# One early-fusion layer on one core: loads issued by GpSimd, a second layernorm applied by ScalarE, a fused gate product with odd gates on GpSimd

## The chip, the core and the metric

The kernel runs on one core of one Trainium2 chip. The metric is the device time of one execution in microseconds (us). TensorE multiplies matrices; VectorE, ScalarE and GpSimd work on tiles of 128 partitions; SyncE only issues DMAs. The profile's names are PE, DVE, ACT, POOL and SP.

## The reference

`x` is (8, 512, 256, 4) and `txt` (8, 128, 256), all in fp32.

```python
h = einsum('bhid,oi,od->bho', x, weighted_sum, weight)   # (8, 512, 256)
h = concatenate([h, txt], axis=1)                        # 640 tokens a batch
h = h + attention(layernorm(h))      # 16 heads of 64, biases, softmax
h = h + ffn(layernorm(h))

def ffn(x):            # hidden size 768, weights rounded to 4 bits in blocks of 32
    x = act_qdq(x)     # round to 16 bits with ONE scale: max |x| over the whole tensor / 32767
    up = act_qdq(x @ lpbq_dequant(w_up).T)
    gate = act_qdq(x @ lpbq_dequant(w_gate).T)
    sig = fixed_qdq_u16(sigmoid(gate))
    gate = act_qdq(gate * sig)
    o = act_qdq(gate * up)
    return o @ lpbq_dequant(w_down).T
```

Each `act_qdq` needs a maximum over all batches before the first element can be rounded. These maxima cut the feed-forward part into stages that can't overlap.

## The kernel before

**Numbers.** Products that must be exact are made from pairs of fp16 values, a high and a low half, in three passes. A "low part" is the instruction that subtracts the high half from the fp32 value.

**Start (until about 181 us).** TensorE reduces `x` to tokens, tile by tile (`tok(b, i)`, L482, 32 tiles of 128 tokens, PSUM banks 0 to 3). ScalarE copies each into `h_all` (`copy_h`, L826). ScalarE's queue first issues all weight loads: four for attention, three for the feed-forward part, biases, and eight for the text rows (L813 to L821). VectorE takes the maxima of the weights (L1062 to L1073), GpSimd joins them across partitions (L402), VectorE rounds the feed-forward weights to 4 bits (L1091 to L1094) and then forms the low halves of the four attention weights (L1100). TensorE turns the feed-forward weights in six halves between tokens (`turn_ffn`), ScalarE takes their high halves (L861), VectorE their low halves (L1113). After the sixth half TensorE waits for its low half. Only then come the statistics of the first layernorm for batches 0, 1, ... (`stats1`: moments L1173, a guess and three Newton steps on 5 elements), applied by ScalarE (`normalise1`, L831), turned by TensorE (`turn_x`, L496, in three parts through banks 6, 7 and again 6, so that the third part waits for the low part of the first), and split by ScalarE (L838) and VectorE (`low_x`, L1212). GpSimd adds the output bias and stores h (`store_tokens`, L409, L411).

**Attention (181 to 1579 us).** 64 slots of about 22 us, one for a pair of heads of a batch: slot S is b = S // 8, s = S % 8. In each of five steps p, each engine follows an order that is written out (`pe_slot`, `act_slot`, `dve_slot`): scores (L570), a second score product for the row maxima (L547) that VectorE reduces (`maximum`, L1236), exponentials (L870), values (L584), row sums on GpSimd (L448). TensorE may not write the next scores for the maxima until VectorE has reduced the last. From batch 1 on, the second layernorm of the batch before is worked in between: moments in s = 2 and 3, Newton steps in s = 4 and at (5, 0) and (5, 1) (`next_step`, L1141 to L1143), then `normalise2` on VectorE at (5, 2), (5, 3) and (5, 4) (L1164) and the maximum of the result at (6, 1) (L1296). TensorE turns the rows from (5, 4) to (7, 3), and SyncE stores h2 when all five tiles are normalised. The last batch does this after the last slot with nothing beside it.

**Feed-forward.** 48 units (batch b, sixth f of the hidden size) of 128 x 640. The gate stage projects the gate (L788); ScalarE copies a unit out of PSUM (L1004), VectorE takes its maximum (L1471). VectorE also quantises the next batch's input: int16 (L1460), high half (L1463), low half (L1465). TensorE can be three units ahead of the copies. The up stage then does per unit: ScalarE copies up (L1004), quantises the gate (`gq`, L1022), takes the sigmoid (`sg`, L1024); GpSimd rounds it to uint16 (`sq`, L463); VectorE multiplies (L1495), takes the maximum of up (L1497) and of the product (L1499); SyncE writes up to DRAM from one of three buffers. The product stage reads up back in 30 chunks of 1024, two in a loop: ScalarE quantises both factors (L1031, L1033), VectorE multiplies and takes the maximum (L1515, L1519). The down stage quantises the result and projects it (L802). Between the stages, `tensor_max` joins a maximum across partitions: VectorE reduces, GpSimd runs `partition_all_reduce` (`all_max`, L454), and VectorE computes the scale (`quant_scale`).

## Time and profile before

| | us |
|---|---|
| three runs | 1987.76, 1989.08, 1992.7 (median 1989.08) |
| the profiled execution | 1984.87, its span 1983.1 |
| busy in the span | TensorE 1756.9, VectorE 1321.1, ScalarE 1146.6, GpSimd 1041.3 |

The span is what the profile covers; 1.77 us of the execution lie around it. The granted TensorE clock was 0.963 of full speed over the span. In the profile a row such as `[9.01 <-ACT h_all L826]` says that the engine was idle for 9.01 us before the instruction and that a ScalarE instruction of line 826 ended it. "issue" as a releaser is time in which the engine waited for nothing that the profile shows.

### The profile page before, as it was taken

How to read it: one execution, taken by the hardware profiler on the slowest of the kernel's cores; microseconds unless marked ns; L12 is line 12 of the kernel's file. 1: busy time of each engine (PE TensorE's matmuls, PEld its weight loads, DVE VectorE, ACT ScalarE, POOL GpSimd, SP SyncE). 2: the span in 40 equal slices, each digit the busy share in tenths (PEclk: the TensorE clock that was granted, in tenths of full speed). 3: DMA queues.
4: the chain of work that ended last, by engine and by line, in shares of the span. 5: the costliest groups of instructions: out<-in, count | busy, mean ns of one | idle time of the engine just before them, and what ended most of it. 6: DMA issues, size and time to landing. Idle time of an engine off the chain costs nothing.

```text
span 1983.1 us, 39626 instructions
## 1 busy us (share of the span) xinstructions
PE 1756.9 (89%) x14812; PEld 1018.5 (51%) x14812; DVE 1321.1 (67%) x2009; ACT 1146.6 (58%) x1785; POOL 1041.3 (53%) x717
## 2 busy tenths in 40 slices
PE   6998899999999999999999999999999879782079
PEld 5775444554554455455545545554554457541068
DVE  4696555567556755765675576567557566798976
ACT  0455566566656665666666666566666524797900
POOL 0044677666767666776666676667667600231000
PEclk8999999999999999999999999999999989896589
DMA  7340001000100100010010001001100100234623
GB/s 282 135 157 33 28 15 29 22 15 15 42 21 15 42 15 22 15 42 15 22 42 15 15 22 41 15 15 35 29 15 15 48 14 0 106 152 155 214 93 127
DMA packets 75552, 106.49 MB, mean 54 GB/s; under 512 B 26368, under 2 KB 50816, under 8 KB 75392
## 3 DMA queue, kind: packets, MB, share of 16 engines
q1 hardware_dynamic: 63280, 86.08, 13.5%
q10 hardware_dynamic: 10704, 12.99, 1.9%
q0 software_dynamic: 1408, 5.24, 0.8%
q8 instruction: 106, 1.74, 0.4%
q14 instruction: 54, 0.44, 0.1%
HBM read 72.17 MB, written 31.78 MB: 52 GB/s over the span
## 4 chain that ended last, share of the span: by engine, by line
PE 66%; issue 13%; ACT 10%; DVE 8%; ACTq 2%; POOL 1%; DMA 0%; SPq 0%; POOLq 0%; DVEq 0%
PE ps L570 16%; PE ps L584 15%; PE ps L526 10%; PE ps L604 5%; PE ps L613 5%; ACT probs L870 5%; PE ps L802 4%; PE ps L547 4%; PE ps L482 3%; ACT gq L1022 2%; PE ps L595 2%; DVE nmax L1236 2%; POOL psum_p L448 1%; ACT ubuf L1004 1%; PE ps L536 1%
## 5 line engine op out<-in xcount | busy, mean ns | idle before, releaser
L870 ACT ACTIVATE probs<-ps,sc 128x640 f32<-128x640 f32 x640 | 507.9, 794 | 502.6 <-PE ps L570 497.5
L1236 DVE TENSOR_REDUCE nmax<-ps 128x2 f32<-128x640 f32 x640 | 525.7, 821 | 334.0 <-PE ps L547 329.0
L448 POOL TENSOR_TENSOR psum_p<-psum_p,probs 128x640 f32<-128x640 f32 x384 | 614.0, 1599 | 242.3 <-ACT probs L870 227.1
L584 PE MATMUL ps<-probs,v_part 128*64 128x320 f32 x2560 | 415.7, 445 | 0.0
L448 POOL TENSOR_TENSOR psum_p<-probs 128x640 f32<-128x640 f32 x128 | 200.1, 1564 | 189.9 <-ACT probs L870 189.9
L584 PEld LDWEIGHTS ps<-probs,v_part 128*64 128x64 f32 x2560 | 155.3, 136 | 161.2 <-issue 75.7
L547 PE MATMUL ps<-KH,QH 64*128 64x320 f16 x1280 | 193.7, 299 | 28.1 <-DVE nmax L1236 27.7
L570 PE MATMUL ps<-QH,KL 64*128 64x320 f16 x1280 | 191.9, 297 | 0.0
L570 PE MATMUL ps<-QH,dk_hi 64*128 64x320 f16 x1024 | 159.0, 307 | 17.7 <-ACT probs L870 13.6
L570 PEld LDWEIGHTS ps<-QH,dk_hi 64*128 64x128 f16 x1024 | 49.1, 92 | 218.4 <-ACT probs L870 120.8
L802 PE MATMUL ps<-down_hi,oh 128*128 128x256 f16 x240 | 66.4, 277 | 100.5 <-DVE ol L1535 100.5
L570 PE MATMUL ps<-QL,dk_hi 64*128 64x320 f16 x1024 | 153.6, 297 | 0.0
L482 PE MATMUL ps<-w,xbuf 128*128 128x256 f32 x512 | 118.9, 390 | 20.5 <-DVE w L1053 9.7
L604 PE MATMUL ps<-wv_hi,X 128*128 128x256 f16 x640 | 120.8, 273 | 0.2 <-DVE X L1212 0.2
L482 PEld LDWEIGHTS ps<-w,xbuf 128*128 128x128 f32 x512 | 98.8, 196 | 35.1 <-DVE w L1053 9.7
L547 PEld LDWEIGHTS ps<-KH,QH 64*128 64x128 f16 x1280 | 63.2, 94 | 82.7 <-DVE nmax L1236 49.7
L454 POOL PARTITION_ALL_REDUCE sc<-sc x4 | 1.5, 367 | 196.3 <-DVE sc L1433 189.4
L526 PE MATMUL ps<-X,wq_hi 128*128 128x320 f16 x512 | 92.3, 303 | 0.0
L1224 DVE SCALAR_TENSOR_TENSOR QL<-ps,b_scaled,QH 128x640 f16<-128x640 f32 x64 | 56.5, 883 | 52.9 <-ACT QH L877 52.9
L526 PE MATMUL ps<-X,wk_hi 128*128 128x320 f16 x512 | 91.8, 302 | 0.0
L788 PE MATMUL ps<-X,up_hi 128*128 x384 | 70.2, 306 | 21.4 <-ACT ubuf L1004 21.4
L1264 DVE TENSOR_TENSOR o_norm<-o_raw,inv_all 128x640 f32<-128x640 f32 x63 | 86.2, 1368 | 4.0 <-DMA inv_all<-inv_scratch 4.0
(212 smaller groups left out, 3359.8 us busy)
## 6 DMA issues: line engine op xcount, KB each, us to landing
inv_all<-inv_scratch SPq DMA_DIRECT2D x126, 160.0 KB, 3.0
xbuf<-x_t SPq DMA_DIRECT2D x32, 512.0 KB, 3.5
u_scratch<-ubuf SPq DMA_DIRECT2D x48, 320.0 KB, 2.2
uin<-u_scratch SPq DMA_DIRECT2D x30, 512.0 KB, 3.4
h_scratch<-h_all POOLq DMA_DIRECT2D x8, 640.0 KB, 3.9
h<-h_scratch SPq DMA_DIRECT2D x8, 640.0 KB, 4.3
h_scratch<-h SPq DMA_DIRECT2D x8, 640.0 KB, 4.0
hin<-h_scratch SPq DMA_DIRECT2D x10, 512.0 KB, 4.9
```

Source lines behind the costliest of these rows:

```text
L448: pool.tensor_tensor(dst, src, probs[:, N % RING, :, :], ALU.add).then_inc(sum_done, 1)
L482: last = mm(ps[:, bank, 0:D], xbuf[i][:, k, d, :], w2[:, k, d, :], start=n == 0, stop=n == KT * DC - 1)
L526: last = mm(proj[:, half, 0:HT], lhs(wt, part), rhs(xp, part, half), start=n < 2, stop=n >= 10)
L547: last = mm(peak[:, h, :], QH[S % SETS][rows, t * 128:(t + 1) * 128], KH[S % SETS][rows, half * HT:(half + 1) * HT], start=True, stop=True)
L570: last = mm(score[:, h, :], lhs[rows, :], rhs[rows, :], start=j == 0 and n == 0, stop=n == len(passes) - 1, skip_group_check=j > 0)
L584: last = mm(av[64 * h:64 * h + 64, :], v_part[S // 2 % 2][:, j, c:c + 64], probs[:, N % RING, h, :], start=j == 0, stop=j == TT - 1)
L604: last = mm(small[:, (j % 2) * 256:(j % 2) * 256 + 256], X[:, at_x:at_x + 128], wt[:, k, c * 256:(c + 1) * 256], start=n == 0, stop=n == 5)
L613: last = mm(small[:, 0:D], ot[:, p, i * 128:(i + 1) * 128], wt[:, p, :], start=n == 0, stop=n == 11)
L802: last = mm(ps[:, 4 * k + j, 0:D], ot[k][:, f, j * 128:(j + 1) * 128], wt[:, f * D:(f + 1) * D], start=m == 0, stop=m == 3 * FT - 1)
L870: fn(probs[:, N % RING, :, :], score, ACT.Exp, scale=S_SCORE).then_inc(prob_ready, 1)
L1236: v.tensor_reduce(nmax[:, S % 2, 2 * t:2 * t + 2, half], peak, op=ALU.max, axis=AX.X, negate=True).then_inc(top_free, 1)
L1264: v.tensor_tensor(two(o_norm[:, :]), two(o_raw[S % 2][:, :]), inv_all[:, :, :], ALU.mult).then_inc(o_normed, 1)
```

## The change

- **Loads.** GpSimd issues the three feed-forward weights, the biases and the text rows, once `x_loaded[1]` is there and ahead of everything else that it does; ScalarE issues only the four attention weights.
- **Start.** VectorE interleaves the low halves of attention and feed-forward weights with the first two batches' statistics. ScalarE normalises batch 0 between the fifth and the sixth half, and its wait for `w_lo_ready` stands two batches later. For b < 4 the third part of `turn_x` goes through bank 2.
- **Second layernorm.** VectorE makes the five shifts (`rows2`), ScalarE applies them at (5, 2), (6, 0) and (6, 2); the maximum is at (7, 3). The same holds for the last batch after the slots.
- **Gate stage.** ScalarE makes int16 and high half of batches 1 to 7 and VectorE only the low half, behind the unit f = 3. VectorE takes a second, signed maximum of each gate unit: 36 in this stage, 4 while GpSimd joins the maximum, 8 in the next stage.
- **Up stage.** One VectorE instruction forms the product and its (negated) maximum; the greatest product on the other side is computed from the greatest gate. GpSimd quantises the gate of odd units. `gq` has three buffers. The loops over units are written out. ScalarE waits for the gate scale ahead of the first copy.
- **Exchanges.** The joins for the up stage and the product stage go through TensorE and PSUM (`spread_tops`); `all_max(2)` and `all_max(3)` are gone.
- **Product stage.** Three chunks in a loop with three buffers; GpSimd quantises the third chunk of up.

The core of the diff (declarations, most removed lines and parts that repeat a pattern are left out; the indentation is cut by two steps):

```diff
         @block.gpsimd
         def _(pool):
+    pool.wait_ge(x_loaded[1], 16)
+    for i, w in enumerate((w_up, w_gate, w_down)):
+        pool.dma_start(ffn_raw[i][:, :].rearrange("p (k n) -> p k n", k=(FT, FT, KT)[i]), w.rearrange("(k p) n -> p k n", p=128)).then_inc(ffn_w_loaded, 16)
+    for i, bias in enumerate((bq, bk, bv)):
+        pool.dma_start(b_raw[:, i, :], bias).then_inc(bias_loaded, 16)
+    pool.dma_start(bo_row[:, :], bo.unsqueeze(0).to_broadcast([128, D])).then_inc(bias_loaded, 16)
+    for b in range(B):
+        pool.dma_start(h_all[:, b * TT + TT - 1, :], txt[b]).then_inc(txt_loaded, 16)
     pool.memset(ident[:, :], 0.0).then_inc(const_ready, 1)
...
+    unit_g = lambda n: G[:, n % FT, n // FT * T:n // FT * T + T]
+
+    def gate_quantised(n):
+        if n >= 3:
+            pool.wait_ge(p_ready, n - 2)
+        pool.tensor_scalar(gq[n % 3][:, :], unit_g(n), S_GM, 1.0, ALU.mult, ALU.mult).then_inc(odd_gq_ready, 1)
+
+    def sigmoid_quantised(n):
+        pool.wait_ge(sg_ready, n + 1)
+        if n >= 2:
+            pool.wait_ge(p_ready, n - 1)
+        pool.tensor_scalar(sq[n % 2][:, :], sg[n % 2][:, :], 65536.0, 1.0, ALU.mult, ALU.mult).then_inc(sq_ready, 1)
+
+    pool.wait_ge(scales_ready, 2)
+    for n in range(UNITS):
+        if n % 2 == 0:
+            gate_quantised(n + 1)
+        sigmoid_quantised(n)
+        if n == 20:
+            pool.wait_ge(gtop_ready, 1)
+            pool.tensor_scalar(gq_top[:, :], gtop[:, :], S_GM, 1.0, ALU.mult, ALU.mult).then_inc(gq_top_ready, 1)
+        if n == 24:
+            pool.wait_ge(sg_top_ready, 1)
+            pool.tensor_scalar(sq_top[:, :], sg_top[:, :], 65536.0, 1.0, ALU.mult, ALU.mult).then_inc(sq_top_ready, 1)
+    pool.wait_ge(scales_ready, 3)
+    for c in range(NG // 3):
+        pool.wait_ge(u_loaded[2], 16 * (c + 1))
+        pool.wait_ge(t_ready, 3 * c + 3)
+        pool.tensor_scalar(uq[2][:, :], uin[2][:, :], S_UM, 1.0, ALU.mult, ALU.mult).then_inc(uq_ready[2], 1)
...
-        bank, tiles = ((6, (0, 1)), (7, (2, 3)), (6, (4,)))[part]
+        bank, tiles = ((6, (0, 1)), (7, (2, 3)), (2 if b < 4 else 6, (4,)))[part]
         if part == 1:
             pe.wait_ge(small_free, v_uses)
-        if b or part == 2:
-            pe.wait_ge(x_lo_ready, 3 * b + (0, -1, 1)[part])
+        if b:
+            pe.wait_ge(x_lo_ready, 3 * b + ((-2, -1, 0) if b < 4 else (-2, -1, 1) if b == 4 else (0, -1, 1))[part])
         pe.wait_ge(xn_ready, TT * b + tiles[-1] + 1)
...
                                 m += 1
                 last.then_inc(unit_done, 1)
     pe.wait_ge(unit_copied, 3 + 2 * UNITS)
+
+    def spread_tops(k, n):
+
+        pe.wait_ge(red_ready, k + 1)
+        for i in range(n):
+            last = nc.tensor.transpose(ps[0:1, 4 + k, i * 128:(i + 1) * 128], sc[:, 30 + i:31 + i], ident[:, :])
+        last.then_inc(tops_turned, 1)
+        pe.wait_ge(tops_reduced, k - 1)
+        mm(ps[:, 4 + k, 256:256 + n], ident[0:1, 0:1].to_broadcast([1, 128]), top_row[0:1, 0:n], start=True, stop=True).then_inc(tops_spread, 1)
+
+    spread_tops(2, 2)
+    spread_tops(3, 1)
     with pe.Fori(0, ND // 2) as c:
         for k in range(2):
...
                 src = ps[:, bank + m, 0:384].rearrange("p (f n) -> p f n", n=128)
             fn(dst, src, ACT.Copy, scale=wmul[:, 4 + w:5 + w]).then_inc(ffn_hi_ready, 1)
-    act.wait_ge(w_lo_ready, 4)
+        if n == 4:
+            normalise1(0)
     def exponentials(N):
         act.wait_ge(score_ready, N + 1)
...
             dst = X32[:, b * (XB // 2):b * (XB // 2) + KT * T].rearrange("p (k t) -> p k t", k=KT)[:, :, i * 128:(i + 1) * 128]
             fn(dst, small[:, 0:D].rearrange("p (k t) -> p k t", k=KT), ACT.Copy).then_inc(small_free, 1)
+    def normalise2(b, tiles):
+        act.wait_ge(row2_ready, b + 1)
+        for j in tiles:
+            fn(xn2[:, j, :], h2[:, j, :], ACT.Identity, bias=nmr2[:, j:j + 1], scale=rs[:, 0, j:j + 1]).then_inc(xn2_ready, 1)
+
     def act_slot(S):
+        b, s = divmod(S, PAIRS)
...
                 normalise1(LATE)
+            if b and (s, p) in ((5, 2), (6, 0), (6, 2)):
+                normalise2(b - 1, {(5, 2): (0, 1), (6, 0): (2,), (6, 2): (3, 4)}[s, p])
     def tokens_pair(b, t, first=lambda: None):
...
+    for n in range(UNITS):
+        b, f = divmod(n, FT)
+        if f == 1 and b + 1 < B:
+            act.wait_ge(xl_ready, b + 1)
+            fn(xq[:, :], X32[:, (b + 1) * (XB // 2):(b + 1) * (XB // 2) + KT * T], ACT.Copy, scale=S_XI).then_inc(xq_chain, 1)
+        if f == 2 and b + 1 < B:
+            act.wait_ge(xq_chain, b + 2)
+            fn(X[:, (b + 1) * XB:(b + 1) * XB + KT * T], xq[:, :], ACT.Copy).then_inc(xh_ready, 1)
+        copy_unit(n, f, G[:, f, b * T:(b + 1) * T])
     fn(warm[:, :], ones[:, 0:1], ACT.Sigmoid)
...
+            act.wait_ge(u_stored[f % 3], 16 * (n // 3))
+            act.wait_ge(u_max, n - 2)
+        copy_unit(UNITS + n, f, ubuf[f % 3][:, :])
+        if n % 2 == 0:
+            if n >= 3:
+                act.wait_ge(p_ready, n - 2)
+            fn(gq[n % 3][:, :], G[:, f, n // FT * T:n // FT * T + T], ACT.Copy, scale=S_GM).then_inc(gq_ready, 1)
+            act.wait_ge(gq_ready, n // 2 + 1)
+        else:
+            act.wait_ge(odd_gq_ready, n // 2 + 1)
+        if n >= 2:
+            act.wait_ge(sq_ready, n - 1)
+        fn(sg[n % 2][:, :], gq[n % 3][:, :], ACT.Sigmoid, scale=S_G).then_inc(sg_ready, 1)
+        if n == 22:
+            act.wait_ge(gq_top_ready, 1)
+            fn(sg_top[:, :], gq_top[:, :], ACT.Sigmoid, scale=S_G).then_inc(sg_top_ready, 1)
     act.wait_ge(scales_ready, 3)
...
+    with act.Fori(0, NG // 3) as c:
+        for k in range(3):
+            act.wait_ge(t_ready, 3 * c + k + 1)
+            fn(tq[k][:, :], Gf[:, bass.ds(c * 3 * GC + k * GC, GC)], ACT.Copy, scale=S_TM).then_inc(tq_ready, 1)
+            if k < 2:
+                act.wait_ge(u_loaded[k], 16 * (c + 1))
+                fn(uq[k][:, :], uin[k][:, :], ACT.Copy, scale=S_UM).then_inc(uq_ready[k], 1)
     od = out.rearrange("b (j p) d -> (b j) p d", p=128)
     with act.Fori(0, ND // 2) as c:
...
+    def rows2(b):
...
         if (s, p) in ((5, 0), (5, 1)):
             next_step(link2[b])
-        if s == 5 and p >= 2:
-            normalise2(b, ((0, 1), (2,), (3, 4))[p - 2])
-        if (s, p) == (6, 1):
+        if (s, p) == (5, 1):
+            rows2(b)
+        if (s, p) == (7, 3):
             maximum2(b)
     def late_norm(s, p):
...
                 late_norm(s, p)
     dve.wait_ge(txt_loaded, 16 * B)
...
+    attn_low(0)
+    ffn_low(0)
+    moments1(0)
+    guess1(0)
+    ffn_low(1)
+    for n in range(3):
+        steps1(0, n)
+    rows1(0)
+    ffn_low(2)
+    attn_low(1)
+    ffn_low(3)
+    moments1(1)
+    guess1(1)
+    ffn_low(4)
+    for n in range(3):
+        steps1(1, n)
+    rows1(1)
+    ffn_low(5)
+    attn_low(2)
+    attn_low(3)
...
+    rows2(B - 1)
     maximum2(B - 1)
     scale_link = Ready(dve, scale_chain)
...
+    def tensor_max(k, parts, between=lambda: None):
         for n, p in enumerate(parts):
             ins = v.tensor_reduce(sc[:, 30 + n:31 + n], p, op=ALU.max, axis=AX.X)
             if n < len(parts) - 1:
                 scale_link(ins, wait=False)
         ins.then_inc(red_ready, 1)
+        between()
+        if k >= 2:
+            m = len(parts)
+            dve.wait_ge(tops_turned, k - 1)
+            v.tensor_reduce(top_row[0:1, 0:m], ps[0:1, 4 + k, 0:128 * m].rearrange("p (m n) -> p m n", n=128), op=ALU.max, axis=AX.X).then_inc(tops_reduced, 1)
+            dve.wait_ge(tops_spread, k - 1)
+            return [ps[:, 4 + k, 256 + n:257 + n] for n in range(m)]
         dve.wait_ge(red_done, k + 1)
         return [sc[:, 18 + 2 * k + n:19 + 2 * k + n] for n in range(len(parts))]
...
+        v.tensor_tensor(part(b, 1), xq[:, :], part(b, 0), ALU.subtract).then_inc(xl_ready, 1)
+
+    unit_g = lambda n: G[:, n % FT, n // FT * T:n // FT * T + T]
+
+    def gate_max(n):
+        dve.wait_ge(unit_copied, 3 + n + 1)
+        v.tensor_reduce(gmax[:, n:n + 1], unit_g(n), op=ALU.max, axis=AX.X, apply_absolute_value=True).then_inc(g_max, 1)
+
+    def gate_top(n):
+        v.tensor_reduce(gpos[:, n:n + 1], unit_g(n), op=ALU.max, axis=AX.X).then_inc(g_pos, 1)
+
+    TOPS = 36
     dve.wait_ge(h2_stored, 16 * B)
...
+    v.tensor_scalar(xq[:, :], X32[:, 0:KT * T], S_XI, None, ALU.mult).then_inc(xq_chain, 1)
+    dve.wait_ge(xq_chain, 1)
+    v.tensor_copy(part(0, 0), xq[:, :]).then_inc(xh_ready, 1)
+    low_of_x(0)
+    for n in range(UNITS):
+        b, f = divmod(n, FT)
+        gate_max(n)
+        if n < TOPS:
+            gate_top(n)
+        if f == 3 and b + 1 < B:
+            low_of_x(b + 1)
     dve.wait_ge(g_max, UNITS)
...
+    top, = tensor_max(1, [gmax[:, :]], lambda: [gate_top(n) for n in range(TOPS, TOPS + 4)])
     scale_link(v.scalar_tensor_tensor(S_RED, pow2[:, 5:6], 1.0 / W_SCALE, S_X, ALU.mult, ALU.mult))
     quant_scale(top, S_RED, S_G, S_GM).then_inc(scales_ready, 1)
...
+    for n in range(UNITS):
+        dve.wait_ge(sq_ready, n + 1)
+        v.tensor_tensor_reduce(out=unit_g(n), in0=gq[n % 3][:, :], in1=sq[n % 2][:, :], scale=-1.0, scalar=0.0, op0=ALU.mult, op1=ALU.max,
+                               accum_out=pmax[:, n:n + 1]).then_inc(p_ready, 1)
+        dve.wait_ge(unit_copied, 3 + UNITS + n + 1)
+        v.tensor_reduce(umax[:, n:n + 1], ubuf[n % 3][:, :], op=ALU.max, axis=AX.X, apply_absolute_value=True).then_inc(u_max, 1)
+        if TOPS + 4 + n < UNITS:
+            gate_top(TOPS + 4 + n)
+        if n == 12:
+            dve.wait_ge(g_pos, UNITS)
+            v.tensor_reduce(gtop[:, :], gpos[:, :], op=ALU.max, axis=AX.X).then_inc(gtop_ready, 1)
+        if n == 30:
+            dve.wait_ge(sq_top_ready, 1)
+            v.tensor_tensor(pmax[:, UNITS:UNITS + 1], gq_top[:, :], sq_top[:, :], ALU.mult).then_inc(p_max, 1)
+    dve.wait_ge(p_max, 1)
+    dve.wait_ge(p_ready, UNITS)
+    dve.wait_ge(u_max, UNITS)
     u_top, p_top = tensor_max(2, [umax[:, :], pmax[:, :]])
     scale_link(v.scalar_tensor_tensor(S_RED, pow2[:, 4:5], 1.0 / W_SCALE, S_X, ALU.mult, ALU.mult))
     scale_link(quant_scale(u_top, S_RED, S_U, S_UM))
     scale_link(v.tensor_scalar(S_RED, S_G, 1.0 / 65536, None, ALU.mult))
...
+    quant_scale(p_top, S_RED, S_T, S_TM, -1.0).then_inc(scales_ready, 1)
+
+
+    dve.sem_inc(t_ready, 3)
+    with dve.Fori(0, NG // 3) as c:
+        for k in range(3):
+            dve.wait_ge(tq_ready, 3 * c + k + 1)
+            dve.wait_ge(uq_ready[k], c + 1)
+            v.tensor_tensor(Gf[:, bass.ds(c * 3 * GC + k * GC, GC)], tq[k][:, :], uq[k][:, :], ALU.mult).then_inc(t_ready, 1)
+        for k in range(3):
+            dve.wait_ge(t_ready, 3 * c + k + 4)
+            v.tensor_reduce(omax[:, bass.ds(c * 3 + k, 1)], Gf[:, bass.ds(c * 3 * GC + k * GC, GC)], op=ALU.max, axis=AX.X, apply_absolute_value=True).then_inc(t_max, 1)
     dve.wait_ge(t_max, NG)
     top, = tensor_max(3, [omax[:, :]])
     scale_link(v.tensor_scalar(S_RED, S_T, S_U, None, ALU.mult))
...
```

## Rows read from the trace of the kernel before

**Rows 1.** Stages: length, busy PE, PEld, DVE, ACT, POOL (instructions), clock, DMA
```profile
91.40:181.00 89.60, 77.06 (x434) 59.98 (x435) 74.25 (x225) 42.15 (x86) 31.07 (x18) 0.98 0.33 112
181.00:1579.00 1398.00, 1342.25 (x12046) 701.33 (x12047) 885.42 (x1319) 873.94 (x1402) 971.87 (x639) 1.00 0.08 24
...
1607.80:1690.20 82.40, 82.37 (x590) 58.72 (x591) 52.97 (x70) 34.64 (x49) 0.00 (x0) 0.97 0.00 0
...
1703.60:1807.80 104.20, 77.67 (x504) 47.42 (x504) 104.17 (x144) 98.56 (x137) 33.31 (x46) 0.93 0.39 148
...
1814.40:1890.70 76.30, 0.00 (x0) 0.00 (x0) 69.29 (x60) 65.94 (x60) 0.00 (x0) 0.50 0.63 199
```

**Rows 2.** Timeline, start: start us, us, engine, instruction, [idle <-releaser]
```profile
11.39 0.54 POOL L398 TENSOR_SCALAR_AFFINE_SELECT ident<-ident 128x128 f32<-128x128 f32 x2 [10.30 <-issue]
...
33.53 1.28 ACT L826 ACT_TABLE_LOAD   x1 [33.53 <-issue]
...
35.35 33.04 PE L482 MATMUL ps<-w,xbuf 128*128 128x256 f32 x144 [9.01 <-ACT h_all L826]
36.34 0.18 DVE L1066 TENSOR_REDUCE bmax<-b_raw 128x3 f32<-128x24 f32 x1 [6.53 <-DMA bo_row<-bo]
...
91.45 3.72 PE L482 MATMUL ps<-w,xbuf 128*128 128x256 f32 x16 [1.85 <-DVE down_lo L1113]
...
102.44 1.19 POOL L411 DMA_DIRECT2D h_scratch<-h_all  x1 [0.32 <-POOL h_all L409]
```

**Rows 3.** Busy us by stretch, columns as in rows 1, first loads
```profile
10.00:36.00 26.00, 16.99 (x66) 14.16 (x66) 9.22 (x7) 2.46 (x5) 0.54 (x2) 0.86 1.04 376
```

**Rows 4.** TensorE's waits, 91 to 128 us: total, times, longest
```profile
PE ps L496 <- DVE X L1212: 3.5, 2, 2.0
```

**Rows 5.** TensorE's waits from 639.6 to 668.6 us, sixth slot of a batch
```profile
PE ps L547 <- DVE nmax L1236: 2.1, 2, 1.2
```

**Rows 6.** VectorE's timeline in that slot
```profile
649.35 1.45 DVE L1143 SCALAR_TENSOR_TENSOR rs<-rs 128x5 f32<-128x5 f32 x1
...
660.67 3.05 DVE L1164 TENSOR_SCALAR xn<-h,bn,rs 128x256 f32<-128x256 f32 x2
```

**Rows 7.** Groups of the run: busy us, mean ns; last, timeline
```profile
L831 ACT ACTIVATE xn<-h_all,rs 128x256 f32<-128x256 f32 x40 | 20.4, 589 | 5.8 <-DVE rs L1199 5.8
...
L1100 DVE SCALAR_TENSOR_TENSOR wq_lo<-wq_raw,wmul,wq_hi 128x2048 f16<-128x2048 f32 x1 | 2.4, 2352 | 0.0
...
1599.95 1.70 DVE L1164 TENSOR_SCALAR xn<-h,bn,rs 128x256 f32<-128x256 f32 x5
```

**Rows 8.** Groups from 1704 to 1804 us: busy us, mean ns | idle before
```profile
L1024 ACT ACTIVATE sg<-gq,sc 128x640 f32<-128x640 int16 x46 | 38.1, 828 | 1.5
L1022 ACT ACTIVATE gq<-G,sc 128x640 int16 x46 | 37.7, 819 | 6.7 <-DVE G L1495 6.6
...
L1495 DVE TENSOR_TENSOR G<-gq,sq 128x640 int16 x46 | 37.2, 809 | 0.0
...
L463 POOL TENSOR_SCALAR sq<-sg 128x640 uint16<-128x640 f32 x46 | 33.3, 724 | 68.6 <-ACT sg L1024 43.5 <-DVE G L1495 25.1
```

**Rows 9.** Timelines at the up stage's start and at the exchanges behind
```profile
1693.39 0.83 ACT L1024 ACTIVATE sg<-gq,sc 128x640 f32<-128x640 int16 x1
...
1701.39 1.42 POOL L463 TENSOR_SCALAR sq<-sg 128x640 uint16<-128x640 f32 x2 [10.55 <-issue]
1702.33 1.15 DVE L1495 TENSOR_TENSOR G<-gq,sq 128x640 int16 x1 [10.42 <-POOL sq L463]
...
1811.67 0.37 POOL L454 PARTITION_ALL_REDUCE sc<-sc  x1 [6.96 <-issue]
1812.08 0.16 DVE L1503 SCALAR_TENSOR_TENSOR sc<-pow,sc 128x1 f32<-128x1 f32 x1 [3.97 <-POOL sc L454]
...
1891.39 0.21 DVE L1522 TENSOR_SCALAR sc<-sc 128x1 f32<-128x1 f32 x1 [0.50 <-POOL sc L454]
```

**Rows 10.** Instructions of line 454: ns min/median/max, first and last start
```profile
L454 POOLq MODIFY_POOL_CONFIG  x4: 7/11/12, 1579.9 to 1804.7; - x4
```

179 lines of the change are left out of this document (51 added, 128 removed).

## The prediction

> **What bounds the kernel now.** I read the busy time by stage first, because the stages have different limits [rows 1]. The 64 attention slots take 1398 us of the span of 1983.1, with TensorE busy for 1342.25: only 56 us there are not TensorE. The projection of the gate is TensorE's too (82.37 of 82.4). The stage that projects "up" and forms the gate product is not: in 104.2 us VectorE is busy for 104.17 (144 instructions, 0.72 us each, three per unit, so 2.17 us a unit for 46 units), ScalarE for 98.56, GpSimd for 33.31, TensorE for 77.67. The stage that multiplies gate by up has VectorE busy for 69.29 of 76.3 (60 instructions, 1.15 us each), ScalarE for 65.94. The start has its own trouble. The timeline [rows 2] shows ScalarE's first instruction at 33.53, since it was issuing loads until then, and TensorE idle for 9.01 us until ScalarE emptied a bank. VectorE waited until 36.34 for the last of the loads that it needs. From 91.4 to 181 TensorE is idle for 12.5 us.
>
> **1. The start.** The feed-forward weights, biases and text rows leave ScalarE's queue for GpSimd's. ScalarE then has four loads to issue and can copy from about 12 us, so TensorE's hole of 9.01 us closes: its next nine token tiles (33.04 us) end at 59.4 instead of 68.4. VectorE's chain does not move by as much. The DMA engines are full from 10 to 36 us at 376 GB/s [rows 3], the bytes are the same, and TensorE now asks for more x tiles meanwhile. So its loads still end at about 36 us, and with three queues in rotation the attention weights can come later than before: between 0 and 5 us late. From 68.4 the six turned weight halves and the tokens between them took TensorE 21.2 us (to 91.45 less the wait of 1.85, [rows 2]), so it is through at 80.6. VectorE has dequantised by 59.2 as before; between two pairs of low halves it now has 2.4 to 3 us of first statistics, in gaps of 3, and the sixth pair is done at about 82; with loads 5 us late, at 87. TensorE takes up tokens there instead of at 91.45 [rows 2], and the first normalised rows are ready by then. Behind it the waits for VectorE's low parts, 3.5 us until 128 us [rows 4], fall with the third bank. But VectorE is then itself busy for 9 of 10 us, with periods of about 9.7 us a batch, so little is gained on top. That gives 10 to 15 us; I take 12.
>
> GpSimd's new queue: 15 loads, each issued in at most 1.19 us (the store of 640 rows, [rows 2]), end about 25 us if nothing holds them. Only then come its identities and the first all-reduce. The first affine select sat behind 10.30 us of "issue" [rows 2] and a change of instruction kind costs 6.96 us later [rows 9], so the all-reduce is ready at about 42, just when VectorE wants it (42.17 before). If the queue is held up by transfers, as ScalarE's was (its loads were issued until 33.5), it is some 7 us late; then the step gives 5. Bounds: 4 to 15 us gained.
>
> **2. Second layernorm on ScalarE, 7 batches in the slots.** TensorE's waits around it are the same in every batch [rows 5]: 2.1 us for VectorE's maxima in two places. Of these, 1.2 come from the Newton step, which stays; 0.9 come from two normalisations that took 3.05 us together [rows 6]. That part goes. In its place VectorE gets one instruction of 5 elements behind the Newton step, and such ones took up to 1.45 there [rows 6]; between that and nothing I take 0.6. ScalarE's five at 0.589 each [rows 7] lie in places where it idles 1 to 2 us for TensorE. So -0.3 a batch, -2 in all; bounds -6 (all 0.9 goes, no price) and +3.
>
> **3. Last batch and entry of the feed-forward.** No cover here: five on ScalarE, 2.9 us at 0.589, against 1.70 on VectorE [rows 7], and the maximum, the store of h2 and the first quantisation all come behind them: +1.1.
>
> **4. Gate projection.** ScalarE takes two thirds of the quantisation (about 2.8 us a batch beside six copies of 0.70, in a batch of 9.8): hidden. VectorE gets 36 more reductions at 0.73: 12 a batch and the low part are 9.5 us of 9.8. The low part of the next batch now stands behind the fourth maximum and its twin, 3.2 us after TensorE's fourth unit (a copy, two reductions, the low part), and TensorE has two units, 3.3 us, left: +0.2 in each of six batches, and somewhat more at first. +1.5, bounds 0 and +4. Four more reductions (2.9 us) stand before the gate scale, but behind the request to GpSimd; GpSimd's change of kind (step 5) covers them.
>
> **5. Up stage.** Per unit, from rows of [rows 8]: ScalarE had a copy, the gate at 0.819 and the sigmoid at 0.828, 46 of each in 100 us (2.18 a unit, with some overlap of neighbours); half of the gate's, 0.75 with its overlap, goes to GpSimd and leaves 1.80. VectorE had three instructions of 0.72; the product and its maximum become one, priced from 0.81 (a product alone) to 1.54 (the pair, at the distance of 0.73 in which two follow each other); I take 0.9, as it also writes a maximum. Its floor is 0.83 + 0.73 = 1.56. GpSimd has 1.5 at 0.724 = 1.09. What joins them is the access to SBUF: the one product that met a GpSimd instruction took 1.15 instead of 0.81, ending 0.68 after GpSimd's two (1701.39 and 1.42) [rows 9]. The old order had the two never overlap. Now GpSimd has three instructions in two units, and VectorE's reductions can cover two of them; the third (0.72) adds to VectorE's pair of units: (2 x 1.56 + 0.72)/2 = 1.92. The first eight units carry another reduction of gate (2.31 each). So 8 x 2.31 + 40 x 1.92 = 95.3 us. The Trainium skill ("GPSIMD Engine Reference", "Key points") has GpSimd contend with VectorE's instructions that have two SBUF inputs; the trace agrees with its 1.15, and without that rule the sum would be 7 us less.
>
> It starts earlier, too. In [rows 9] GpSimd's first product-side instruction began at 1701.39, 7.2 us after its input (1694.22): the change of kind stands there behind a wait. With a single wait it stands ahead of it, as at 1579.9, when the slots end, ahead of an all-reduce whose input is there only some 23 us later [rows 10], so I start it behind the all-reduce, at 1690.8, and have the first product at 1699.3. If it stays behind the wait, +3.6. From 1699.3, 95.3 us end at 1794.6, against 1807.8: -13. Bounds: -20 (1.80 a unit) and -3 (the fused one costs its pair).
>
> **6. Maxima across partitions.** The exchange for u and p took 3.97 us with its change of kind [rows 9]. Two turns on TensorE, a short reduction, one matmul and four handovers are some 1.7: -2.3. The third exchange took 0.5 [rows 9] without a change, so there the new way costs +1.
>
> **7. Product stage.** ScalarE loses a third of the u part and is no longer beside the limit. VectorE has 30 x 2 x 1.14 = 68.4 and one gap in three chunks instead of in two: 76.3 becomes about 74. -2.5, bounds -4 and 0. GpSimd's third chunk runs in VectorE's three reductions.
>
> **Sum.** -12 - 2 + 1.1 + 1.5 - 13 - 2.3 + 1 - 2.5 = -28. The profiled execution took 1984.87 (span 1983.1 and 1.8 around it), so 1956.7; the median of the runs, 1989.08, is 4.2 above it and gives 1961. I say 1959.
>
> **Rivals.**
> *GpSimd's queue at the start is late (0.20).* For: its 10.30 us behind "issue", the full DMA engines. Against: the estimate above just fits. Step 1 gives 5: 1966.
> *The fused instruction costs its pair (0.17).* VectorE stays at 2.2 a unit; only the earlier start is left of step 5, -4: 1968. For: nothing in the trace shows this instruction. Against: a fused multiply-subtract on 2048 elements took 2352 ns [rows 7], no more for an element than the plain product. The Trainium skill ("Vector Engine (DVE) Microarchitecture Reference", "Points that are easy to get wrong") says that a fused two-tensor form with two SBUF sources that are not bf16 runs at half rate for lack of a port for the accumulator. By it this rival holds; the row of 2352 ns speaks against, though it has no accumulator.
> *Slower than before (0.04).* The same instruction at 1.54, and strictly exclusive with GpSimd's 1.09, with handovers 0.3: 2.9 a unit, 139 us where 108.5 lie between 1699.3 and 1807.8, so +31 in place of -13: 2003. It decides from 2.6 us a unit on, where it eats the 15 us of the other steps.
> *Everything hides (0.18).* 1.80 a unit (-20) and 15 at the start: 1949.
> The forecast itself has 0.41.
>
> **Numbers.** About 0.3% (6 us) is what a measurement of this kernel can tell from no change. The range 1943 to 1978 holds the forecast, the first two rivals and most of the fourth; some 0.15 lie outside. Faster 0.93, same 0.03, slower 0.04.
>
> **What would show it.** TensorE without a hole at 26 to 35 us, and tokens again at 82 to 87; GpSimd's first all-reduce at 42 or later (rival one). In the sixth slot of a batch the waits for maxima fall from 2.1 to about 1.8. The fused instruction's mean: near 0.9, or 1.5. The period of the up stage's sigmoids: 1.9. VectorE's products stretched where GpSimd runs. The wait for the second exchange below 2 us. I am wrong if the up stage takes over 105 us, or if the start gives less than 4.

## The result, and the profile after

The changed kernel takes 1963.5 us (median of 4 runs, 1961.8 to 1963.8); the kernel before took 1990.2 beside it (1987.8 to 1992.7). The ratio is 0.9864 with a 95% interval of 0.9847 to 0.9881: 26.7 us gained. Taken again it was 0.9886 (0.9871 to 0.9901). The profiled execution took 1961.8, its span is 1960.0, 23.1 less than the span before. The forecast was 1959. The total came out, but by luck: two large terms of the forecast were too good and one was too poor.

First the stages of the changed kernel, which answer to [rows 1] (columns as there: the stretch, its length, busy time by engine, the granted clock, the DMA share, GB/s). They are the way from the tokens to the first slot, the slots, the gate projection, the up stage, the product stage and the down stage.

```profile
90.80:174.60 83.80, 77.42 (x434) 61.47 (x435) 65.65 (x175) 39.62 (x81) 26.96 (x16) 0.96 0.36 118
174.60:1578.30 1403.70, 1347.97 (x12045) 703.10 (x12045) 863.67 (x1291) 890.51 (x1437) 969.46 (x639) 0.99 0.08 24
...
1608.20:1693.10 84.90, 83.27 (x589) 58.25 (x590) 68.98 (x91) 50.04 (x63) 0.00 (x0) 0.97 0.00 0
1702.55:1790.00 87.45, 74.36 (x516) 48.51 (x516) 87.44 (x154) 80.67 (x117) 62.20 (x72) 0.98 0.44 173
1794.75:1867.25 72.50, 0.00 (x0) 0.00 (x0) 68.11 (x60) 53.04 (x50) 13.31 (x10) 0.50 0.61 203
1875.10:1960.00 84.90, 80.67 (x720) 71.36 (x720) 57.95 (x67) 0.00 (x0) 0.00 (x0) 0.98 0.36 111
```

The slots take 1403.7 us where they took 1398.0, with TensorE busy for 5.7 us more on as many instructions; the up stage takes 87.4 in place of 104.2, the product stage 72.5 in place of 76.3. Read as a ledger of the profiled runs, by the same event in both:

| stretch | forecast | measured |
|---|---|---|
| start, to the fifth attention slot | -12 | -5.75 |
| from there to the 62nd slot | -2 | +6.9 |
| last two slots | 0 | -1.8 |
| entry of the feed-forward | +1.1 | +1.1 |
| gate projection | +1.5 | +2.6 |
| last gate maximum to the last reduction of the up stage | -13 | -20.7 |
| exchange for u and p | -2.3 | -1.9 |
| product stage | -2.5 | -3.8 |
| third exchange (+0.5), down stage (-0.2) | +1 | +0.3 |
| sum | -28 | -23.1 |

Next the timeline of the start after the change, which answers to [rows 2]: start, us, engine, instruction, and in brackets the idle time before it with what ended it.

```profile
8.74 43.38 PE L520 MATMUL ps<-w,xbuf 128*128 128x256 f32 x192 [8.74 <-DVE w L1118]
59.59 5.47 PE L520 MATMUL ps<-w,xbuf 128*128 128x256 f32 x16 [7.47 <-ACT h_all L868]
...
90.86 5.21 PE L520 MATMUL ps<-w,xbuf 128*128 128x256 f32 x16 [4.59 <-DVE down_lo L1178]
...
9.14 1.14 POOL L406 DMA_DIRECT2D up_raw<-w_up  x1 [8.70 <-DMA xbuf<-x_t]
...
42.19 2.29 DVE L1129 TENSOR_REDUCE amax<-wo_raw 128x1 f32<-128x2048 f32 x1 [7.81 <-DMA wo_raw<-wo_t]
...
49.91 0.16 DVE L1138 SCALAR_TENSOR_TENSOR amax<-bmax,amax 128x3 f32<-128x3 f32 x1
...
85.98 2.77 DVE L1252 TENSOR_TENSOR rs<-rs 128x5 f32<-128x5 f32 x1
```

TensorE's hole at 26 to 35 us is gone: 12 tiles run in one piece. But a new one of 7.47 us opens at 52, because VectorE waited until 42.19 for the fourth attention weight, so that its last maximum is ready at 49.9 and not at 42. ScalarE's order has the four high halves of the attention weights (from 51.50 on) ahead of its next copy, so TensorE's banks stay full. TensorE takes up tokens at 90.86, against 91.45. What the start gained lies behind that point. TensorE's waits until 181 us (total, times, longest), in the kernel before and then in the changed one:

```profile
PE ps L496 <- DVE X L1212: 4.4, 3, 2.0
...
PE ps L496 <- ACT xn L831: 2.9, 2, 2.5
```

```profile
PE ps L520 <- DVE down_lo L1178: 4.6, 1, 4.6
...
PE ps L642 <- DVE X L1273: 1.3, 1, 1.3
```

The waits for the low part of the turned tokens (4.4 us) and for normalised rows (2.9) are gone; one of 1.3 is new. From the tokens to the first slot TensorE's lead grows from 0.6 to 6.4 us.

The sixth slot of a batch, third batch, TensorE's and VectorE's timelines and GpSimd's instruction beside them; it answers to [rows 5, 6]:

```profile
646.94 0.45 PE L585 MATMUL ps<-KH,QH 64*128 64x320 f16 x2 [2.17 <-DVE nmax L1297]
647.32 2.40 PE L622 MATMUL ps<-probs,v_part 128*64 128x320 f32 x8
...
645.08 1.08 DVE L1351 SCALAR_TENSOR_TENSOR nmr<-bn,rs 128x5 f32<-128x5 f32 x1
646.08 0.81 DVE L1297 TENSOR_REDUCE nmax<-ps 128x2 f32<-128x640 f32 x1
...
644.98 1.15 POOL L438 TENSOR_TENSOR KL<-dk,dk_hi 128x512 f16<-128x512 f32 x1
```

The new instruction (L1351, 5 elements) takes 1.08 us where the next maximum is due, and the wait for that maximum grows from the 1.2 of [rows 5] to 2.17. The new instruction ends at 646.16, GpSimd's of 1.15 beside it at 646.13. Behind the wait eight products take 2.40 us; the same eight take 1.30 in the second batch, behind the same wait:

```profile
470.80 0.31 PE L585 MATMUL ps<-KH,QH 64*128 64x320 f16 x2 [2.17 <-DVE nmax L1297]
471.04 1.30 PE L622 MATMUL ps<-probs,v_part 128*64 128x320 f32 x8
```

The windows behind the wait in the third and in the fifth batch show why (columns as before, the clock third from the end): it was granted at 1.2 GHz (0.51) in one and at 2.4 GHz (1.00) in the other.

```profile
646.94:650.36 3.42, 3.42 (x16) 1.31 (x18) 1.47 (x2) 0.34 (x1) 0.00 (x0) 0.51 0.00 0
...
1002.20:1005.60 3.40, 3.40 (x30) 1.68 (x32) 2.42 (x4) 1.39 (x3) 0.43 (x1) 1.00 0.00 0
```

Last the up stage, where most of the gain is. Its instructions on VectorE, ScalarE and GpSimd over one pair of units answer to [rows 8]; CUSTOM is the fused product.

```profile
1749.80 1.37 DVE L1579 CUSTOM_DVE_ANT_0 G<-gq,sq 128x640 f32<-128x640 int16 x1
...
1751.10 0.81 DVE L1582 TENSOR_REDUCE umax<-ubuf 128x1 f32<-128x640 f32 x1
1751.83 0.81 DVE L1579 CUSTOM_DVE_ANT_0 G<-gq,sq 128x640 f32<-128x640 int16 x1
...
1750.05 0.84 ACT L1086 ACTIVATE sg<-gq,sc 128x640 f32<-128x640 int16 x1
1750.79 0.68 ACT L1056 ACTIVATE ubuf<-ps 128x640 f32<-128x640 f32 x1
1751.37 0.82 ACT L1086 ACTIVATE sg<-gq,sc 128x640 f32<-128x640 int16 x1
1752.09 0.69 ACT L1056 ACTIVATE ubuf<-ps 128x640 f32<-128x640 f32 x1
1752.67 0.82 ACT L1080 ACTIVATE gq<-G,sc 128x640 int16<-128x640 f32 x1
...
1749.70 0.79 POOL L480 TENSOR_SCALAR gq<-G,sc 128x640 int16<-128x640 f32 x1
```

A fused product alone takes 0.81, as a plain one did. The one that meets GpSimd's gate quantisation takes 1.37. The pair lasts 3.50 us, and neither VectorE nor ScalarE has a gap in it.

### The profile page after: what moved, and what is told of

It is laid out like the page before. It is cut to its first block, busy times and chain, and to the rows that moved or that the text cites. A ratio compares the mean times of both kernels' runs of the same rounds, so it can differ in the third digit from the quotient of the medians.

```text
span 1960.0 us, 38838 instructions
## 1 busy us (share of the span) xinstructions
PE 1760.5 (90%) x14819; PEld 1021.2 (52%) x14819; DVE 1296.0 (66%) x2015; ACT 1148.6 (59%) x1806; POOL 1089.4 (56%) x766
## 4 chain that ended last, share of the span: by engine, by line
PE 67%; DVE 14%; ACT 10%; issue 5%; DMA 2%; POOL 1%; ACTq 0%; DVEq 0%; SPq 0%; POOLq 0%
PE ps L608 16%; PE ps L622 14%; PE ps L564 10%; PE ps L642 5%; ACT probs L913 5%; PE ps L651 5%; PE ps L826 4%; PE ps L852 4%; PE ps L585 4%; DVE G L1579 2%; DVE umax L1582 2%; DMA wo_raw<-wo_t 2%; PE ps L633 2%; PE ps L520 1%; DVE nmax L1297 1%
## 5 line engine op out<-in xcount | busy, mean ns | idle before, releaser
L642 PE MATMUL ps<-wv_lo,X 128*128 128x256 f16 x320 | 87.2, 273 | 0.0
L438 POOL TENSOR_TENSOR KL<-dk,dk_hi 128x512 f16<-128x512 f32 x64 | 82.2, 1284 | 4.8 <-ACT dk_hi L928 4.8
L1290 DVE TENSOR_TENSOR KL<-k,KH 128x128 f16<-128x128 f32 x64 | 18.7, 292 | 98.0 <-ACT k L924 98.0
```

Of the source, the lines that this page charges most:

```text
L438: pool.tensor_tensor(KL[S % SETS][:, 128:T], dk[:, :], dk_hi[S % 2][:, :], ALU.subtract).then_inc(dk_lo_ready, 1)
L642: last = mm(small[:, (j % 2) * 256:(j % 2) * 256 + 256], X[:, at_x:at_x + 128], wt[:, k, c * 256:(c + 1) * 256], start=n == 0, stop=n == 5)
```

## The experiments

Each kernel is the changed one with one edit. Times are medians, ratios are to the kernel before, beside which each was run; the yardstick of the changed kernel is 1963.5 us. Runs 1 to 4 shared their runs of the kernel before (median 1986.1 us), so did 5 and 7 to 9 on another chip (1988.8), and 6 and 10 to 12 on a third (1987.9). A difference of 2 or 3 us across these groups is therefore not shown by medians alone. No run takes back the gate stage's change or the exchanges for u and p alone; their terms stand in the ledger only.

**1. The changed kernel again.**

> The changed kernel once more, as the yardstick for the others of this chip. In its first profile TensorE ran at half clock for 3.4 us behind the sixth slot's wait of 2.17 us in batches 2, 3, 5 and 6 of the seven, and at full clock behind the same wait in batches 1, 4 and 7. Theory A (the wait makes the fall possible, chance decides in which batches): the seven waits of 2.17 us are there again, the half-clock stretches fall in another set of batches, 2 to 6 of them, the time is 1964 give or take 3. Theory B (something fixed in those four batches): the same four again.

1963.5 us (0.9886). The waits of 2.17 us stand where they stood. They are six and not seven: in the last batch the wait is 1.34 in the first profile and 1.35 here. The half-clock stretches followed in batches 2, 3, 4 and 5, in the first profile in 2, 3, 5 and 6. So it is not a fixed set (theory A). In all nine profiled kernels with this place unchanged (the first, this one, runs 4 to 10), 37 of 55 waits of 2.17 us were followed by such a stretch. The slots lost 7.0 us again. The start's lead at the fifth slot was 3.1 us here, not 5.75: TensorE was at half clock for longer behind its hole (granted clock from 90 to 98 us 0.57 in place of 0.79). The kernels of runs 2, 3 and 7 to 10 have the same start; their leads there were 3.4, 3.2, 5.9, 7.1, 3.7 and 1.6.

**2. The rows of the second layernorm one place later.**

```diff
-                if (s, p) == (5, 1):
+                if (s, p) == (5, 2):
                     rows2(b)
...
-                    if b and (s, p) in ((5, 2), (6, 0), (6, 2)):
+                    if b and (s, p) in ((5, 3), (6, 0), (6, 2)):
```

> The one small instruction that forms the rows for ScalarE's second layernorm moves from behind the Newton step of the sixth slot to behind the next pair of maxima, where VectorE was idle for 2.3 us; ScalarE's first two normalisations move one place later. Theory A (the longer wait in the sixth slot costs 1 us in each of seven batches, and is what lets TensorE's clock fall): the wait for the maximum there falls from 2.17 to about 1.2 us, no half-clock stretch of 3.4 us follows in any batch, the sixth slot is back at 21.3 us in each; 7 x 0.97 and 4 x 1.6 us are gained against the changed kernel: 1951, -12 (-9 to -13). Theory B (the half-clock stretches have another cause, such as the shift of the whole program in time): they stay in about four batches and only the 6 us of the wait are gained: 1958.

1950.9 us (0.9828, 0.9814 to 0.9841), 12.6 faster than the changed kernel. TensorE and VectorE in the third batch's sixth slot:

```profile
647.48 0.31 PE L585 MATMUL ps<-KH,QH 64*128 64x320 f16 x2 [1.18 <-DVE nmax L1297]
647.72 1.30 PE L622 MATMUL ps<-probs,v_part 128*64 128x320 f32 x8
...
648.99 0.15 DVE L1351 SCALAR_TENSOR_TENSOR nmr<-bn,rs 128x5 f32<-128x5 f32 x1
```

The wait is 1.18, as in the kernel before, the clock stays at 2.4 GHz from 230 us to the end of attention, and the instruction that took 1.08 takes 0.15. Theory A.

**3. The second layernorm of batches 0 to 6 back on VectorE.**

```diff
-                if (s, p) == (5, 1):
-                    rows2(b)
...
+                if s == 5 and p >= 2:
+                    for j in ((0, 1), (2,), (3, 4))[p - 2]:
+                        v.tensor_scalar(xn2[:, j, :], h2[:, j, :], bn2[:, j, 0:1], rs[:, 0, j:j + 1], ...)
```

> Undoes the second layernorm's move in the slots: VectorE normalises batches 0 to 6 as before the change, the last batch stays on ScalarE. Theory A (the move itself cost the attention stage 5 us): the slots are as in the kernel before, 0 us lost from slot 4 to slot 61 instead of 6.9, and the 1.8 us that the last two slots gained are given back; 5 us faster than the changed kernel: 1959 (1956 to 1961). Theory B (the loss comes from elsewhere): 1 to 3 us slower than the changed kernel, by the two normalisations of 3.05 us on VectorE.

The maximum is back at (6, 1), and ScalarE's three calls are gone. 1958.2 us (0.9859), theory A. From the fifth to the 62nd slot it keeps its distance to the kernel before within 0.2 us. So this part of the change cost 5 us as it was written; with the rows one place later (run 2) it gains 7 against VectorE's way. The move was good, its place was not. One half-clock stretch is left here, in the seventh slot of the last batch, from 1540.7 us on, behind a wait of 1.06 us with two of 0.48 in the 6 us before it.

**4. The feed-forward maxima first.**

```diff
+            dve.wait_ge(ffn_w_loaded, 48)      # three maxima by block, then the biases
...
             dve.wait_ge(attn_w_loaded, 48)     # wq, wk, wv
             dve.wait_ge(wo_loaded, 16)         # wo last
-            dve.wait_ge(ffn_w_loaded, 48)
```

> VectorE takes the maxima of the three feed-forward weights and of the biases first and those of the four attention weights last. In the changed kernel it stood idle for 7.8 us until 42.19 for the fourth attention weight, while the feed-forward weights had landed by about 28 us; 5.5 us of maxima came behind. Theory A (VectorE's chain behind the last load sets when TensorE resumes tokens): the first all-reduce starts at about 45 instead of 50.2, TensorE's hole of 7.5 us at 52 shrinks to about 2.5, tokens are taken up at about 86 instead of 90.9, and 5 us are gained against the changed kernel: 1959 (1957 to 1961). Theory B (another queue ends last at 85 to 91, such as TensorE's own turned halves): under 2 us gained.

1958.5 us (0.9859), 5.0 faster. The profile, beside that of run 1, shows 3.4 of them: the all-reduce at 47.12 in place of 50.40, tokens again at 88.01 in place of 91.06, the first slot 3.4 earlier. Beside the first profile of the changed kernel the first slot is not earlier, and the lead of 6.7 us at the fifth slot lies among the 1.6 to 7.1 of the kernels without this edit: the gain stands on the medians and on the all-reduce, not on the lead. VectorE now waits until 30.85 for the last feed-forward weight, and the fourth attention weight came at 44.50. Theory A in the chain; tokens came 2 us later than I said.

**5. The 15 loads back on ScalarE's queue.**

```diff
-                pool.dma_start(ffn_raw[i][:, :]..., w...).then_inc(ffn_w_loaded, 16)
+                act.dma_start(ffn_raw[i][:, :]..., w...).then_inc(ffn_w_loaded, 16)
```

(and so for biases and text rows)

> The 15 loads of feed-forward weights, biases and text rows go back to ScalarE's queue; all else as in the changed kernel. Theory A (the three queues share the same DMA bandwidth, so what TensorE gains at 26 to 35 us it gives back at 52): TensorE's hole of about 9 us at 26 to 35 returns, the fourth attention weight lands at about 27 instead of 42, the first all-reduce is at 42.2 instead of 50.3, the hole of 7 to 8 us at 52 is gone, and TensorE takes up tokens at 89.5 to 91, as in the changed kernel (91.0): within 2 us of it, 1962 to 1966. Theory B (the loads' move is what the start gained, as predicted): tokens again 5 us or more later, 1969 or more.

1966.5 us (0.9891, 0.9873 to 0.9910): the ratio of run 1, 0.9886, lies inside this interval, the first one, 0.9864, just outside. The hole of TensorE is back, VectorE's chain is early again:

```profile
34.29 34.35 PE L512 MATMUL ps<-w,xbuf 128*128 128x256 f32 x144 [9.52 <-ACT h_all L867]
93.44 1.78 PE L512 MATMUL ps<-w,xbuf 128*128 128x256 f32 x7 [3.59 <-DVE down_lo L1177]
...
27.48 2.27 DVE L1128 TENSOR_REDUCE amax<-wo_raw 128x1 f32<-128x2048 f32 x1
```

The fourth weight's maximum is taken at 27.5, the all-reduce is at 41.10. TensorE resumes tokens 2.6 us later than after the change, but at full clock, and its lead at the fifth slot is 5.2 us. Theory A, though tokens came 2.4 us later than it said (93.4 for 91) and the time is 0.5 us above its range: the loads' move opened one hole as it closed another. The waits of 4.4 and 2.9 us are gone here too: tokens come 2.0 us later than in the kernel before, and the fifth slot 5.2 us earlier.

**6. Statistics first, then all low parts.**

```diff
-            attn_low(0); ffn_low(0); moments1(0); guess1(0); ffn_low(1); ...
+            stats1(0); stats1(1)
+            for i in range(4): attn_low(i)
+            for n in range(6): ffn_low(n)
```

> VectorE takes the first two batches' statistics, then the four attention weights' low parts, then the six pairs of feed-forward low halves, in the order of the kernel before; loads stay on GpSimd's queue, the third bank for the turned tokens stays. Theory A (what the start gained comes from the interleaving, not from the loads' queue): the sixth pair of low halves is done 6 to 9 us later, TensorE resumes tokens at 97 to 100 instead of 91, its first attention slot begins 5 to 8 us later; 1969 to 1972, which gives back the start's whole gain. Theory B (the third bank and the moved waits behind it carry the gain): tokens late as in A, but the slots within 2 us of the changed kernel: 1963 to 1966.

This is not the order of the kernel before, though my expectation calls it that: there the low parts came first and the statistics behind them. Here 10.0 us of statistics (66.0 to 76.0) and four low parts of 2.3 stand ahead of the first feed-forward low half. 1976.1 us (0.9939), 12.5 slower than the changed kernel. TensorE waits where the third turned half is due:

```profile
86.35 1.51 PE L551 MATMUL ps<-ident,gate_raw 128*128 128x128 f32 x6 [13.78 <-DVE up_lo L1178]
103.33 5.41 PE L520 MATMUL ps<-w,xbuf 128*128 128x256 f32 x16 [1.85 <-DVE down_lo L1178]
```

Tokens come at 103.3, the fifth slot 13.2 us later than in the first profile of the changed kernel and 10.6 later than in run 1. Against theory B, and more than theory A said (tokens at 97 to 100). The run prices this order, in which the low halves wait for all statistics. What the interleaving gives against the old order, low parts first, it does not show; that stays open. Behind the tokens the two waits of 4.4 and 2.9 us are gone here as well.

**7. The fused instruction as a pair.**

```diff
-                v.tensor_tensor_reduce(out=unit_g(n), in0=gq[n % 3], in1=sq[n % 2], scale=-1.0, ..., accum_out=pmax[:, n:n + 1])
+                v.tensor_tensor(unit_g(n), gq[n % 3][:, :], sq[n % 2][:, :], ALU.mult)
...
+                v.tensor_reduce(pmax[:, n:n + 1], unit_g(n), op=ALU.min, axis=AX.X)
```

> The fused product and maximum of the up stage becomes a product and a reduction again, the odd gates stay with GpSimd. A pair of units takes 3.49 us in the changed kernel: VectorE's two products of 1.29 and 0.73 and two reductions of 0.73. Theory A (the fused instruction costs what a plain product costs, so its gain is a whole reduction of 0.73 a unit): VectorE gets two more reductions a pair, and GpSimd's third instruction may then hide behind them: 4.4 to 4.95 us a pair, the up stage 18 to 35 us longer, 1982 to 1998. That is no faster than the kernel before, or slower. Theory B (the gate's move to GpSimd is what shortened the stage): 3.5 to 3.8 us a pair, under 8 us slower than the changed kernel.

It leaves out the minus sign of the product. 1989.9 us, ratio to the kernel before 1.0012 (1.0001 to 1.0022): the whole gain is gone. Three instructions in each of two units and their distances:

```profile
1745.76 1.00 DVE L1580 TENSOR_TENSOR G<-gq,sq 128x640 f32<-128x640 int16 x1
1746.68 0.81 DVE L1582 TENSOR_REDUCE umax<-ubuf 128x1 f32<-128x640 f32 x1
1747.41 0.80 DVE L1584 TENSOR_REDUCE pmax<-G 128x1 f32<-128x640 f32 x1
1748.14 0.81 DVE L1580 TENSOR_TENSOR G<-gq,sq 128x640 f32<-128x640 int16 x1
...
1750.33 1.00 DVE L1580 TENSOR_TENSOR G<-gq,sq 128x640 f32<-128x640 int16 x1
```

4.57 us a pair in place of 3.50; 24 x 1.07 = 25.7 of the 26.4 us. Theory A. The converse, the fused instruction with all gates on ScalarE, was not run; ScalarE was busy for 98.56 of 104.2 us before [rows 1], so the gain probably needs both.

**8. GpSimd's gate quantisation cut to 64 columns.**

```diff
-                pool.tensor_scalar(gq[n % 3][:, :], unit_g(n), S_GM, ...)
+                m = T if n == 1 else 64
+                pool.tensor_scalar(gq[n % 3][:, 0:m], unit_g(n)[:, 0:m], S_GM, ...)
```

> GpSimd quantises only 64 of the 640 columns of each odd gate (but for the first one); the rest keeps old values, so the output differs. Its instruction falls from 0.79 to about 0.2 us, everything else stays. Between 1726 and 1758 us VectorE was busy without a gap at 3.50 us a pair, with one product in two stretched from 0.73 to 1.29, and ScalarE without a gap too (0.86 + 0.74 + 0.58 + 0.72 + 0.58 = 3.48). Theory A (ScalarE is the bound by now, and the stretch fills time in which VectorE would wait): the products are back at 0.73, VectorE has gaps of 0.5 us a pair, the pair stays at 3.48 and the time is within 2 us of the changed kernel. Theory B (the shared access of VectorE and GpSimd sets the pace, as predicted): the pair falls to between 2.92 and 3.3 us and 4 to 12 us are gained.

1961.7 us (0.9872), 1.9 from the changed kernel and inside the range of run 1 (1961.1 to 1965.1). The same stretch of VectorE:

```profile
1747.07 0.82 DVE L1580 CUSTOM_DVE_ANT_0 G<-gq,sq 128x640 f32<-128x640 int16 x1 [0.60 <-POOL sq L487]
...
1748.55 0.90 DVE L1580 CUSTOM_DVE_ANT_0 G<-gq,sq 128x640 f32<-128x640 int16 x1
...
1750.55 0.82 DVE L1580 CUSTOM_DVE_ANT_0 G<-gq,sq 128x640 f32<-128x640 int16 x1 [0.36 <-POOL sq L487]
```

The product of 1.37 has become 0.90 and VectorE has gaps of 0.96 us a pair (0.60 + 0.36; I had said 0.5), yet the pair lasts 3.48 us: ScalarE's five instructions fill it (theory A). The stretch by GpSimd is real and costs nothing here, since two engines have the same pace.

**9. The gate's maximum through TensorE.**

```diff
-            all_max(1)
...
+                if f == 1:
+                    spread_tops(1, 1)
```

> The maximum of the gate goes across the partitions by TensorE (a turn, a reduction, one product with a column of ones, between the second and third unit of up), not by GpSimd; three of the four reductions that stood between go behind the gate's scale. Theory A (GpSimd's change of instruction kind begins behind its last all-reduce and takes 7.2 us, and it alone keeps the first product waiting from 1699 to 1702.6): the change now lies behind the first exchange of the feed-forward, some 85 us earlier; the scale is there 2.5 to 3.0 us after the last maximum of gate (4.1 in the changed kernel), GpSimd starts right behind it, the first product begins 6 us after that maximum instead of 9.4: 3 to 4 us gained, 1960. Theory B (the change of kind begins only when the scale is there, or the chain of copy, gate and sigmoid on ScalarE ends as late): 0 to 1 us gained.

1958.7 us (0.9854), 4.8 faster; 4.0 by the spans of this run and of run 1, of which 0.6 were there at the fifth slot already. The exchange itself gives 2.5. GpSimd's first instructions of the up stage, in the changed kernel and then in this one:

```profile
1701.04 0.79 POOL L480 TENSOR_SCALAR gq<-G,sc 128x640 int16<-128x640 f32 x1 [7.22 <-issue]
```

```profile
1699.34 0.80 POOL L479 TENSOR_SCALAR gq<-G,sc 128x640 int16<-128x640 f32 x1 [93.00 <-DVE sc L1540]
...
1702.39 0.83 DVE L1589 CUSTOM_DVE_ANT_0 G<-gq,sq 128x640 f32<-128x640 int16 x1 [0.98 <-POOL sq L485]
```

The 7.22 us of its change of kind are off the path; the first product comes 6.9 us behind the last gate maximum instead of 9.4. Theory A: the last 0.9 of the 3.4 expected went to the turn, which stood behind two units of up and waited 1.3 us for them.

**10. ScalarE quantises all u chunks, still in threes.**

```diff
-                    if k < 2:
-                        act.wait_ge(u_loaded[k], 16 * (c + 1))
-                        fn(uq[k][:, :], uin[k][:, :], ACT.Copy, scale=S_UM)...
+                    act.wait_ge(u_loaded[k], 16 * (c + 1))
+                    fn(uq[k][:, :], uin[k][:, :], ACT.Copy, scale=S_UM)...
```

> In the product stage ScalarE quantises the third u chunk of each three again; the chunks still go in threes. The kernel before took 76.3 us for 30 chunks (2.54 each), the changed one 72.5 (6.78 for three). Theory A (GpSimd's share is the gain): 7.3 to 7.6 us for three, 5 to 8 us slower than the changed kernel: 1969 to 1971. Theory B (three instead of two chunks between VectorE's handovers is the gain, GpSimd's share is hidden anyway): 6.8 to 7.0, at most 2 us slower.

1963.1 us (0.9869): theory B. VectorE's groups of three, in this kernel:

```profile
1829.88 3.48 DVE L1600 TENSOR_TENSOR G<-tq,uq 128x1024 int16 x3
...
1836.66 3.48 DVE L1600 TENSOR_TENSOR G<-tq,uq 128x1024 int16 x3
```

6.78 us from one group of products to the next, as with GpSimd's share. VectorE is full; what is left of the change in this stage, three chunks and three buffers in place of two, is the gain.

**11. The gains put together** (edits 2, 4 and 9, with the turn behind the first unit of up, and ScalarE's first copy ahead of its wait for the scale).

> The rows for the second layernorm later (gained 12.6 us alone), the feed-forward maxima first (5.0), the gate's maximum through TensorE (4.8 alone), here turned behind the first unit of up instead of the second, and ScalarE's first copy ahead of its wait for the gate's scale. Theory A (the parts lie in different stages and add): start -3.5, slots -12, up stage -3 for the exchange and -1.5 for the two details: 1943 (1941 to 1946). Theory B (a part gives its gain back, as a hole of TensorE at half clock): 1947 or more.

1940.8 us (0.9759, 0.9746 to 0.9772): 22.7 under the changed kernel, and 47 under the kernel before it. Theory A: the parts alone gave 12.6 + 5.0 + 4.8 = 22.4; they lie in different stages and add. That the sums agree this well is in part chance: the two details, priced at 1.5, have no run of their own, and by the profile the fifth slot comes 7.0 us earlier than in run 1 where I had said 3.5.

**12. And the entry of the feed-forward.**

```diff
-            normalise2(B - 1, range(TT))
+            normalise2(B - 1, (3, 4))        # VectorE takes tiles 0 to 2
...
+                    sp.wait_ge(last_added, TT)   # last store, was behind xn2_ready
```

> As the run before, and at the entry of the feed-forward: VectorE normalises three tiles of the last batch while ScalarE normalises two, TensorE turns each as it comes, and the store of that batch's rows starts when they are summed and no longer behind the normalisation. In the changed kernel the five on ScalarE took 2.57 us and the first quantisation waited for that store until 1605.5, 6.2 us behind the Newton step. Theory A: the maximum starts 1.5 us earlier, the store is off the path, and the quantisation starts 2 us earlier: 2 us faster than the run before, 1941. Theory B (TensorE's turns at half clock end last): 0 to 1 us.

1940.2 us (0.9756): no difference that can be measured. The chains of waits of run 11 and of this one (start, us, what):

```profile
1589.47 0.90 DVE xq L1569
...
1592.14 11.37 PE ps L830 x72
```

```profile
1586.81 0.90 DVE xq L1580
...
1589.48 12.46 PE ps L837 x72
```

The quantisation does start 2.3 us earlier, measured from the end of attention (which was 0.35 earlier here). But the first 72 products behind it take 12.46 us in place of 11.37. The half-clock stretch ends at the same time in both (at 1594.6 here, at 1595.1 in run 11), so that the 2.7 us by which TensorE started sooner were worked at half clock. Theory B's size came true by another cause than it named.

## Why the prediction was right, and where not

**1. The start: mis-sized, and its mechanism wrong.** I took 12 us, the trace gives 5.75, the repeat 3.1, six further kernels with this start 1.6 to 7.1; about 4, where I had called myself wrong below 4. The failing step is "between 0 and 5 us late": the last of VectorE's maxima was 8.0 us late, and so "tokens again at 82 to 87" failed too, at 90.9. Two things made it late. One is how the loads share the transfers. Until 26.8 us, by when the fourth attention weight had landed before, the x tiles had moved 3.9 MB in both kernels, but ScalarE's queue 3.2 MB in place of 5.0 and GpSimd's 2.2. Only then did more x tiles, which a TensorE without a hole asks for, take part: beside the last 1.0 MB of the attention weights, until 42.2 us, ran 3.1 MB of x and 1.4 of GpSimd's loads. The other is the order in which VectorE takes its maxima: it stands idle for the weight that now lands last, with 5.5 us of work behind it (run 4). The rival of a late GpSimd queue gave the right size, 5, by a wrong cause: GpSimd issued its 15 loads by 18.2 us and then waited 30.6 for VectorE.

What the start did gain came where I had put next to nothing ("so little is gained on top"): the waits of 4.4 and 2.9 us behind the tokens. By what TensorE waited for, the first is the third bank's and the second that of the earlier statistics; no run takes them apart. Run 5 shows that the loads' move gained nothing. The Trainium skill ("DMA: Bandwidth & Descriptors", "Rules for kernel authors") says that spreading loads over issuing engines does not add bandwidth; the traces agree, with 387 GB/s from 10 to 36 us after 376 [rows 3], and add that it changes which load is last.

**2. Second layernorm: wrong sign.** I had -0.3 a batch, bounds -6 to +3, and the slots lost 6.9, 1.8 of which came back in the last two. I had priced the new instruction "between nothing and 1.45, I take 0.6"; it took 1.08, and 0.15 one place later (run 2). And I did not ask what a longer wait does to TensorE's clock. In each of six batches the wait itself cost 0.97 us, in four of them the half-clock stretch behind it 1.5 more. The other half of the step was right: with the two normalisations of 3.05 gone, the seventh slot is 0.8 us shorter. Together that is 6 x 0.97 + 4 x 1.5 - 6 x 0.8 = 7.0; without the clock it would have been 1.

**3, 4. Entry and gate projection.** +1.1 was exact, though my own terms (2.9 less 1.70) give 1.2. +1.5 was 2.6, all of it at the borders of batches, as named: at five of them TensorE's first product comes 0.46 us later than inside a batch (of which the profile counts 0.30 as a wait for the low part of x), at the first 0.30; I had said 0.2 at each. The four reductions ahead of the gate's scale were covered by GpSimd's change of kind, as said.

**5. The up stage: right cause, too dear.** The fused instruction costs its product (0.81 against my 0.9; run 7 shows that all the gain hangs on it). The Trainium skill ("Vector Engine (DVE) Microarchitecture Reference", "Points that are easy to get wrong") has a rule by which a fused form would run at half rate; this instruction, with its int16 sources, did not, at 0.81; whether it is the form that the page means the profile does not show. The first eight units took 2.27 each (2.31 said), the others 1.73, not 1.92. I had added GpSimd's whole third instruction (0.72); the stretch was 0.56 a pair and, by run 8, not even that is on the path, since ScalarE's five instructions fill 3.48 us a pair as well. The change of kind began right behind the all-reduce, as I said, so the first product came 9.4 us behind the last maximum, against 12.2. The rival "everything hides" had this stage right (-20, measured -20.7) and the start wrong. One sum of mine is off: at 1.80 a unit, 8 x 2.31 + 40 x 1.80 = 90.5 us gives -18 and not -20, and the rule of the shared access was worth 5 us in it and not 7.

**6, 7. Exchanges and product stage.** -1.9 for -2.3 and +0.5 for +1: right, by the ledger alone. -3.8 for -2.5: I let VectorE keep a gap that three buffers nearly close; run 10 shows that GpSimd's share has no part in it.

The range 1943 to 1978 held the time. By the profile I had 1956.7 against 1961.8. The sum came that near by luck: 6 us too many at the start, 7 in the slots and 1 in the gate stage stood against 8 too few in the up stage and 1 in the product stage.

## What to carry to other kernels

When loads move to another queue, write down which one lands last and what the engine that waits for it has left to do behind it; take the reductions in the order of landing. Price a tiny instruction in front of a wait of TensorE by what it does to that wait, not by its own length, and look for a place a little later where nobody waits for it. Before pricing contention between two engines, check whether a third is full at the same pace.

## What I had not expected of the hardware

- A wait of 2.17 us in a stream that is otherwise busy was followed by 3.4 us at 1.2 GHz in four of six places, in other places in the next run, and in 37 of 55 over nine kernels. Of the 31 waits of 1.18 in the same slots (the kernel before, runs 2, 3, 11 and 12) none was, nor any of the eight of 1.34 or 1.35. One of 1.06 in run 3 was, with two shorter ones just before it, so that the length of a wait alone does not decide. The last microsecond of wait cost 2.5 where the clock fell.
- A VectorE instruction on 128x5 elements with two inputs in SBUF took 0.15 to 0.17 us, 1.08 or 2.77, by where GpSimd's instruction stood. GpSimd's add of h began at 85.86 us and took 2.88, and the VectorE instruction of 2.77 beside it ended with it. The Trainium skill ("SBUF — State Buffer", "SBUF: two separate sides") calls the shared access an exclusive lock that is held for a whole instruction; the 2.77 fits that. The 128x640 product that met GpSimd's 0.79 went from 0.81 to 1.37.
- The edit that starts TensorE earlier (run 12) moved its work into a half-clock stretch that ended no sooner, and gave back some 1.1 us of 2.3: 72 products in 12.46 us in place of 11.37.
